# A token stage with a deeper pipeline, earlier inputs and full-array dummy products, in a two-layer audio transformer with a mixture of experts

**Trace summary.** One profiled execution on the slowest core, in us unless ns is written; L12 is line 12 of the kernel. 1 busy time (PEld: TensorE's weight loads), 2 busy tenths in 40 slices (PEclk: granted clock), 3 DMA queues, 4 the chain that ended last, 5 costly groups with the idle time before them and its releaser, 6 DMA issues.

```text
span 1751.2 us, 39959 instructions
## 1 busy us (share of the span) xinstructions
PE 1653.5 (94%) x15510; PEld 1363.5 (78%) x15511; DVE 839.3 (48%) x2254; ACT 650.5 (37%) x1860; POOL 385.5 (22%) x433
## 2 busy tenths in 40 slices
PE   3989999999999999999987999999978999989998
PEld 1468888888888788888856999999856777757676
DVE  1335555554555567777663222222226666633312
ACT  1245555555555444344411333332212333322221
POOL 0011110110111244666551000000144554101110
PEclk9999999999999999999998999999969999989997
DMA  9000000000000200010015445545430101000000
GB/s 284 0 1 1 1 1 1 1 1 1 1 2 1 103 9 2 26 30 22 20 45 168 174 168 179 172 170 179 150 112 20 37 22 35 1 13 17 25 18 4
DMA packets 51643, 97.14 MB, mean 55 GB/s; under 512 B 13763, under 2 KB 38000, under 8 KB 50448
## 3 DMA queue, kind: packets, MB, share of 16 engines
q1 hardware_dynamic: 39220, 82.77, 14.1%
q0 software_dynamic: 12288, 12.44, 2.6%
HBM read 78.01 MB, written 16.88 MB: 54 GB/s over the span
## 4 chain that ended last, share of the span: by engine, by line
PE 84%; issue 5%; POOL 4%; DVE 3%; DMA 2%; SPq 1%; ACT 1%; POOLq 0%; ACTq 0%; DVEq 0%
PE ps L591 76%; PE ps L690 3%; DMA region<-in_wo 1%; PE ps L547 1%; POOL rstd L1884 1%; DVE region L1540 1%; PE ps L798 1%; DVE stats L1371 1%; PE ps L845 1%; POOL region L1909 0%; PE ps L548 0%; PE ps L927 0%; POOL xn L1899 0%; PE ps L969 0%; PE ps L753 0%
## 5 line engine op out<-in xcount | busy, mean ns | idle before, releaser
L591 PE MATMUL ps<-region 32*125 32x125 f32 (+9 forms) x8848 | 785.9, 295 | 13.2 <-ACT region L1140 3.7
L591 PEld LDWEIGHTS ps<-region 32*125 32x125 f32 (+8 forms) x8848 | 679.3, 172 | 108.9 <-issue 63.0
L591 PE MATMUL ps<-xTa,region 96*128 96x125 f32 (+2 forms) x1120 | 269.4, 323 | 3.3 <-DVE region L1802 1.7
L591 PE MATMUL ps<-xTb,region 96*128 96x125 f32 (+2 forms) x1120 | 252.0, 308 | 0.0
L591 PEld LDWEIGHTS ps<-xTa,region 96*128 96x128 f32 (+1 forms) x1120 | 170.8, 190 | 54.2 <-issue 42.2
L591 PEld LDWEIGHTS ps<-xTb,region 96*128 96x128 f32 (+1 forms) x1120 | 175.5, 191 | 23.1 <-issue 23.1
L1883 POOL TENSOR_TENSOR rstd<-mv,cst 125x4 f32<-125x4 f32 x48 | 9.5, 197 | 762.9 <-DVE mv L1375 750.9
L1280 ACT ACTIVATE region<-ps 128x768 f32<-128x768 f32 x70 | 56.7, 810 | 224.9 <-PE ps L591 224.9
L1140 ACT ACTIVATE region<-ps,mneg 125x125 f32<-125x125 f32 x384 | 135.0, 384 | 5.7 <-DVE mneg L1421 5.7
L1147 ACT COPY region<-ps 125x375 f32<-125x375 f32 x128 | 54.2, 475 | 179.9 <-PE ps L690 179.9
L405 POOL TENSOR_TENSOR nudge<-cst 1x1 f32<-1x1 f32 x102 | 18.7, 183 | 461.0 <-DMA expert_rows<-region 333.3
(11 more groups left out here) (224 smaller groups left out, 2288.1 us busy)
## 6 DMA issues: line engine op xcount, KB each, us to landing
region<-in_m SPq DMA_DIRECT2D x73, 576.0 KB, 3.7
region<-routed_rows SPq DMA_DIRECT2D x74, 96.0 KB, 2.8
expert_rows<-region SPq DMA_DIRECT2D x70, 96.0 KB, 2.2
region<-in_m SPq DMA_DIRECT2D x1, 4608.0 KB, 13.9
region<-in_a SPq DMA_DIRECT2D x1, 3840.0 KB, 18.7
region<-in_a SPq DMA_DIRECT2D x1, 2880.0 KB, 9.8
out<-region SPq DMA_DIRECT2D x8, 357.0 KB
region<-in_frames SPq DMA_DIRECT2D x1, 1562.5 KB
```

The lines of the kernel that those rows point to most:

```text
L591: return nc.tensor.matmul(o, lhsT, rhs, start=first, stop=last)
```

**Starting point.**

| what | before |
|---|---|
| median of 3 runs | 1760.03 us (1754.18 to 1760.44) |
| time of the profiled execution | 1753.1 us |
| its span in the trace | 1751.2 us |
| TensorE (PE) busy | 1653.5 us, 94% of the span |
| TensorE weight loads (PEld) busy | 1363.5 us, 78% |
| VectorE (DVE) busy | 839.3 us, 48% |
| ScalarE (ACT) busy | 650.5 us, 37% |
| GpSimd (POOL) busy | 385.5 us, 22% |
| mean granted TensorE clock | 0.974 |

**Reference program.**

```python
x = frames * window                                   # 32 clips, 125 frames of 100 samples
f = rfft(x);  power = f.real**2 + f.imag**2           # 51 bins
h = log(power @ mel.T + 1e-6) @ dct.T @ w_proj + b_proj    # 40 mels, 13 coefficients, 192 columns
h = h + attention0(layernorm(h))      # 12 heads of 64; heads scaled by sums of reattn_weights
h = h + routed_layer(h)               # attention of 12 heads of 16, then top 2 of 8 experts
h = h + attention1(layernorm(h))      # 6 heads of 32
h = h + last_layer(h)                 # dense rows and 5 small experts for 6 class rows
```

**Patch.**

- The token stage is unrolled, with two buffers for spectrum, power and logarithm and more PSUM banks: two spectra are made ahead, and the rows of group g-1 are made in the round of group g. The waits are those of the buffers.
- The loads are put in a new order: the small token weights, the frames in four pieces (1, 1, 2 and 4 groups), a few early constants, the bias, the weights of the first attention, and then everything else. The remaining constants have a semaphore of their own, waited for ahead of the second part of the kernel.
- The column sums, the scaling of the output weights and the copy of `region` move behind or into the later rounds of the stage.
- Normalization of the first four clips, the transposes of two clips, and the first keys, queries and values stand inside rounds 1 to 7.
- ScalarE makes one exponential of a single element after the last logarithm.
- Products of zeros with zeros (128 x 128 weights, 192 columns), whose results nobody reads, are added on TensorE: 6 at the start, 10 in round 0, 2 in each of rounds 1 to 4, and 6 after the first scores.

```diff
--- before.py
+++ after.py
 FJ = FF // 128
 E = 8
 TOKENS = CLIPS * T
+PIECES = [(0, 1), (1, 2), (2, 4), (4, GROUPS)]
 REGION = TOKENS + 128
 TILES = (2 * TOKENS - E) // 128 + E
...
             (w_l2[0:DA, 0:576], w_l2[0:DB, 576:1152], [w_l2[:, 1152:1344], w_l2[:, 1344:1536]]),
         ]
 
-        frames = region3[0:FRAME, 0:TOKENS]
-        spectrum = region3[0:2 * BINS, 5000:5000 + GT]
-        power = region3[0:2 * BINS, 4000:4000 + GT]
-        logmel = region3[0:MELS, 4500:4500 + GT]
+        frames = region3[0:FRAME, 6100:6100 + TOKENS]
+        spectrum = region3[0:2 * BINS, 10100:10100 + 2 * GT].rearrange("p (b t) -> p b t", b=2)
+        power = region3[0:2 * BINS, 11100:11100 + 2 * GT].rearrange("p (b t) -> p b t", b=2)
+        logmel = region3[0:MELS, 12100:12100 + 2 * GT].rearrange("p (b t) -> p b t", b=2)
         melw = smallw[0:2 * BINS, 0:MELS]
...
 
         @block.sync
         def _(sp):
-            sp.dma_start(cst[:, :], A["consts"]).then_inc(s_const, 16)
-            sp.dma_start(melw, A["melw"]).then_inc(s_tokw, 16)
+            early = cols["before"][0]
+            def frames_piece(k):
+                a, b = (GT * g for g in PIECES[k])
+                sp.dma_start(frames[:, a:b], A["frames"][:, a:b]).then_inc(s_frames[k], 16)
             sp.dma_start(dct, A["dct"]).then_inc(s_tokw, 16)
             sp.dma_start(wproj, A["wproj"]).then_inc(s_tokw, 16)
             sp.dma_start(dft, A["dft"]).then_inc(s_tokw, 16)
-            sp.dma_start(frames, A["frames"]).then_inc(s_frames, 16)
-            sp.dma_start(rows[:, :], A["rows"].partition_broadcast(128)).then_inc(s_cols, 16)
+            sp.dma_start(melw, A["melw"]).then_inc(s_tokw, 16)
+            frames_piece(0)
+            sp.dma_start(cst[:, 0:early], A["consts"][:, 0:early]).then_inc(s_const, 16)
+            frames_piece(1)
+            sp.dma_start(rows[:, 0:D], A["rows"][:, 0:D].partition_broadcast(128)).then_inc(s_brow, 16)
+            frames_piece(2)
+            frames_piece(3)
+            sp.dma_start(w0a, A["w0a"]).then_inc(s_w0, 16)
+            sp.dma_start(w0b, A["w0b"]).then_inc(s_w0, 16)
             sp.dma_start(colsm[:, 0:46], A["cols"]).then_inc(s_cols, 16)
             sp.dma_start(region1[:, 0:384], A["reat"]).then_inc(s_reat, 16)
             sp.dma_start(region1[:, 384:384 + 26], A["anchor"]).then_inc(s_anc, 16)
-            sp.dma_start(w0a, A["w0a"]).then_inc(s_w0, 16)
-            sp.dma_start(w0b, A["w0b"]).then_inc(s_w0, 16)
-            sp.dma_start(region2[:, 4608:5760], A["wo0"]).then_inc(s_w0, 16)
+            sp.dma_start(rows[:, D:2 * D + 768],
+                         A["rows"][:, D:2 * D + 768].partition_broadcast(128)).then_inc(s_cols, 16)
+            sp.dma_start(region2[:, 4608:5760], A["wo0"]).then_inc(s_wo, 16)
+            sp.dma_start(cst[:, early:ncols], A["consts"][:, early:ncols]).then_inc(s_late, 16)
             sp.dma_start(w_l1[:, :], A["w1"]).then_inc(s_w1, 16)
...
             def mm(o, lhsT, rhs, first=True, last=True):
                 return nc.tensor.matmul(o, lhsT, rhs, start=first, stop=last)
 
-            pe.wait_ge(s_const, 16)
+            pe.wait_ge(s_setp, 1)
+            for k in range(6):
+                mm(ps[:, 2, 0:D], zeros[:, 0:128], zeros[:, :])
             pe.wait_ge(s_tokw, 64)
-            mm(ps[0:MELS, 7, 0:D], dct, wproj).then_inc(s_comb, 1)
-            pe.wait_ge(s_set, 1)
-            mm(ps[:, 6, 0:6], const("pair"), column(HSC, 6)).then_inc(s_hsum, 1)
-            pe.wait_ge(s_set, 2)
-            pe.wait_ge(s_frames, 16)
             def spectra(g):
-                mm(ps[0:2 * BINS, 0, 0:GT], dft, frames[:, bass.ds(g * GT, GT)]).then_inc(s_dft, 1)
-            def tokens(g, more):
+                k = [i for i, (a, b) in enumerate(PIECES) if a <= g < b][0]
+                pe.wait_ge(s_frames[k], 16)
+                wait(pe, s_pow, g - 1)
+                mm(ps[0:2 * BINS, g % 2, 0:GT], dft, frames[:, g * GT:(g + 1) * GT]).then_inc(s_dft, 1)
+            def mel(g):
                 pe.wait_ge(s_pow, g + 1)
-                mm(ps[0:MELS, 1, 0:GT], melw, power).then_inc(s_mel, 1)
-                if more:
-                    spectra(g + 1)
+                wait(pe, s_log, g)
+                mm(ps[0:MELS, 6, 0:GT], melw, power[:, g % 2, :]).then_inc(s_mel, 1)
+            def tokens(g):
+                pe.wait_ge(s_combd, 1)
                 pe.wait_ge(s_log, g + 1)
                 wait(pe, s_hid, g)
                 for b in range(NB):
-                    last = mm(ps[0:T, 2 + b // 2, (b % 2) * D:(b % 2 + 1) * D],
-                              logmel[:, b * T:(b + 1) * T], combined)
+                    last = mm(ps[0:T, 4 + b // 2, (b % 2) * D:(b % 2 + 1) * D],
+                              logmel[:, g % 2, b * T:(b + 1) * T], combined)
                 last.then_inc(s_tok, 1)
 
-            spectra(0)
-            tokens(0, True)
-            with pe.Fori(1, GROUPS - 1) as g:
-                tokens(g, True)
-            tokens(GROUPS - 1, False)
+            def head_sums():
+                pe.wait_ge(s_set, 1)
+                mm(ps[:, 6, 0:6], const("pair"), column(HSC, 6)).then_inc(s_hsum, 1)
 
             def first_layer():
 
                 wo = wo0
                 taken = dict(k=c_ke, q=c_qe, v=c_ve)
 
+                mm(ps[0:MELS, 7, 0:D], dct, wproj).then_inc(s_comb, 1)
+                spectra(0)
+                spectra(1)
+                pe.wait_ge(s_const, 16)
                 def rows_turned(c):
 
...
                         last = mm(ps[0:T, 7, 256:256 + D], OT0[:, c % 2, j, :], wo[:, j, :], j == 0, j == 5)
                     last.then_inc(c_y, 1)
 
-                rows_turned(0)
-                keys(0)
-                queries(0)
-                values(0)
-                rows_turned(1)
-                keys(1)
-                queries(1)
+                def full_array(n, bank):
+                    for _ in range(n):
+                        mm(ps[:, bank, 0:D], zeros[:, 0:128], zeros[:, :])
+                for g in range(GROUPS):
+                    mel(g)
+                    if g == 0:
+                        full_array(10, 2)
+                    elif g <= 4:
+                        full_array(2, 2)
+                    if g + 2 < GROUPS:
+                        spectra(g + 2)
+                    if g == 5:
+                        rows_turned(1)
+                    if g:
+                        tokens(g - 1)
+                    if g == 4:
+                        rows_turned(0)
+                    if g == 5:
+                        pe.wait_ge(s_w0, 32)
+                        keys(0)
+                        queries(0)
+                    if g == 6:
+                        values(0)
+                        keys(1)
+                    if g == 7:
+                        queries(1)
+                tokens(GROUPS - 1)
+                pe.wait_ge(s_pow, GROUPS)
                 scores_of(0)
+                pe.wait_ge(s_log, GROUPS)
+                head_sums()
+                pe.wait_ge(c_xe, 2)
+                full_array(6, 7)
                 for s in range(HALVES):
...
         @block.scalar
         def _(act):
             act.wait_ge(s_const, 16)
-            with act.Fori(0, GROUPS) as g:
+            def log_of(g):
                 act.wait_ge(s_mel, g + 1)
-                nc.scalar.activation(logmel, ps[0:MELS, 1, 0:GT], ACT.Ln,
+                wait(act, s_tok, g - 1)
+                nc.scalar.activation(logmel[:, g % 2, :], ps[0:MELS, 6, 0:GT], ACT.Ln,
                                      bias=const("tiny", MELS)).then_inc(s_log, 1)
 
...
                     nc.scalar.copy(OT0[:, c % 2, 3 * p:3 * p + 3, :].rearrange("p m t -> p (m t)"),
                                    ps[:, 6, 0:3 * T]).then_inc(c_oc, 1)
 
-                queries_taken(0)
+                for g in range(GROUPS):
+                    log_of(g)
+                    if g == 5:
+                        act.wait_ge(s_cols, 32)
+                        queries_taken(0)
+                nc.scalar.activation(nudge[0:1, 6:7], const("tiny", 1), ACT.Exp)
                 queries_taken(1)
...
             V = nc.vector
 
 
-            dve.wait_ge(s_cols, 32)
-            dve.wait_ge(s_reat, 16)
-            dve.wait_ge(s_anc, 16)
-            for t in range(2):
-                c = 384 + 13 * t
-                prod = region1[:, 424 + 8 * t:430 + 8 * t]
-                ch.after(V.tensor_tensor(prod, region1[:, c:c + 6], region1[:, c + 6:c + 12], ALU.mult))
-                ch.after(V.tensor_reduce(mx[:, 0, t:t + 1], prod, AX.X, ALU.add))
-                V.tensor_tensor(column(ANC + t), mx[:, 0, t:t + 1], region1[:, c + 12:c + 13], ALU.mult)
-            V.tensor_reduce(column(HSC, 6), region1[:, 0:384].rearrange("p (j c) -> p j c", j=6),
-                            AX.X, ALU.add).then_inc(s_set, 1)
-            dve.wait_ge(s_comb, 1)
-            V.tensor_copy(combined, ps[0:MELS, 7, 0:D]).then_inc(s_set, 1)
```

(101 more changed lines are left out.)

**Forecast.** TensorE was taken to bound nearly all after the first scores at 105.45 us, which the change leaves alone. From 11 us, 25 + 7 + 7 + 4 + 3 put them at 57, 48 earlier, plus 2: 1709 us, range 1697 to 1732.

**Outcome.** The kernel now needs 2.9% less time.

| what | before | after |
|---|---|---|
| median of 4 runs | 1757.11 us (1752.65 to 1760.44) | 1704.74 us (1700.15 to 1710.40) |
| profiled execution / its span | 1753.1 / 1751.2 us | 1710.4 / 1708.6 us |
| TensorE busy | 1653.5 us, 94% | 1647.9 us, 96% |
| mean granted TensorE clock | 0.974 | 0.966 |

The ratio is 0.9705, with a 95% interval of 0.9662 to 0.9748: the kernel is faster by 52 us. TensorE's busy time hardly moved as a whole. Up to the third scores of the first attention it fell from 76.6 to 58.2 us, dummies included: in the old stage TensorE was busy as well, only slowly.

A forecast was written before the change was run, and what follows sets the result against it.

The forecast's parts named there:

- warm start: After the first scores of the first attention: a warm start with the exponential table already loaded gives 2 us more.
- What the start saves: First 105 us, before the first attention's first scores: what is saved there should reach the kernel's end almost whole.
- accident of order: Ahead of the token stage: 23.49 us waiting for an unneeded transfer, as VectorE scales output weights before squaring the first spectrum.
- The order of the transfers: At the start: loading small weights and first frames first puts first spectra at 7 us, pipeline at about 11, against 32.37.
- The stage runs at the low clock: Token stage: products run at 1.2 GHz, a group taking 3.81 + 2.92 us; array-filling dummies should bring 2.4 GHz early.
- The sum to the first scores: From the pipeline's start at 11 us, the high-rate terms put the first scores at 57 us, 48 earlier than before.
- 25 (groups): Token stage at the high rate: about 25 us for the rest of eight groups.
- 7 (dummies): Token stage at the high rate: 7 us for 18 dummies, 2.92/4 each, halved.
- 7 (projections and turns): Before the first scores, at the high rate: 7 us for projections and turns that took 12.5.
- 4 (slow beginning): Start of the pipeline: 4 us for the slow beginning.
- 3 (waits): Between the pipeline's start and the first scores: 3 us of waits.
- The bad case: Token stage if the clock stays low: 50 + 13 + 12.5 + 3 from 11, so 90 us, a gain of only 16.

**Why the prediction was right, point by point.**

The forecast was 1709 us with a range of 1697 to 1732; the median is 1704.74. That the sum came so close is partly luck: it had the first scores 48 us earlier and 2 more from a warm start, with nothing lost behind them. The first scores came 56 us earlier, and some of that was lost again.

*What the start saves reaches the end nearly whole: right in the median, less so in the profiled run.* The first scores came 56.3 us earlier (105.45 to 49.12 us), and this lead was 57.6 us at the end of the first attention. The median of the kernel gained 52.4 us. The profiled run, the slowest of four, kept 42.6: 9 us went at the turn to the second attention, where the granted clock stood at 0.50 for 20.5 us, and 6 behind it. In all its clock stood at 0.50 for 30.6 us more than before behind the third scores, and half of that is 15.3. The forecast had no term for this.

*The 23.49 us wait for the output weights, which VectorE scales ahead of the stage, is an accident of order: right, but not alone.* With the scaling alone moved behind the stage, the first spectrum waited until 19.42 us for the frames, and the kernel gained only 8.7 us. With the frames in pieces, the first spectrum stands at 5.94 us. The order of the transfers, which the forecast credited, hardly mattered: with the old order kept, and the frames in pieces, the kernel took 1705.0 us.

*The stage runs at the low clock and full-array dummies raise it: right.* The dummies alone, put into the kernel before, made it 26.6 us faster, with groups of 4.2 us in place of 6.6. The rest of the change alone, without dummies, made it 33.7 us faster by the median, with the stage still at the low rate in its trace. At the first scores the two parts add up: 24.4 and 31.8 us make 56.2, and 56.3 were measured for both together. In the time of the kernel they would make 60, and 52 were measured; the 15 us that the profiled run lost behind the third scores are what a trace shows of this difference. One of the four runs without dummies took 1693.9 us, less than any of the changed kernel (1700.2 to 1710.4); the forecast has no case for a stage that comes to the high level by itself, and no trace shows whether this one did.

The forecast did not say which of the dummies raise the level. In the changed kernel's trace the clock rose at 10.6 us, before the ten of round 0, and with only the eight of rounds 1 to 4 left out the kernel took 1698.3 us. Whether the six at the start would do alone was not run; with the old order of loads the clock rose behind these six at 5.3 us, fell again from 8.7 to 15.5, and came back while the ten ran.

*The sum to the first scores: 57 us forecast, 49.1 measured.* From the start of the pipeline at 11 us the terms were 25 (groups), 7 (dummies), 7 (projections and turns), 4 (slow beginning) and 3 (waits). From 11.0 us on there was no slow beginning left, as the first six dummies and the first spectra had used the low rate before that, and TensorE was busy in all of the 38.1 us up to the first scores. The dummies cost 5.9 us: 3.4 for the ten of round 0 (11.02 us to the next product) and 2.5 for the eight later ones (the first scores came that much earlier without them). This leaves 32.2 us for groups, projections and turns, as the forecast's 32. The two terms for slowness and waits were the mis-sized ones: 7 forecast, about nothing measured.

*Two more microseconds from a warm start, with the exponential table already loaded: the number is near, the reason is not.* From the first to the third scores the lead grew from 56.3 to 57.6 us. The table load of 1.28 us did move ahead of the first scores (106.46 us before, 45.81 after). But from the first to the second scores the lead did not grow: they are 4.63 us apart before and 4.96 after, where VectorE adds the last group's bias rows in between. The growth lies between the second and the third scores, 8.29 us apart before and 6.65 after. Before, the granted clock stood at 0.50 there for 3.4 us (111.2 to 114.6), behind a wait of 3.70 us; after, with six dummies in that wait, it stayed up. That the dummies kept it up is likely, but no run leaves out these six alone.

*The bad case, a clock that stays low, was priced at 90 us for the first scores.* With dummies of 32 by 32 weights, which left the level low, they came at 84.4 us and the kernel took 1741.5 us, outside the forecast range. With no dummies at all, the median of 1722.6 us still lies inside it. So a low level alone did not break the range; a low level with dummies to pay for did.

The main cause of the 52 us is thus the token stage's end, 56 us earlier, from two parts of like size. One, 24.6 us, is TensorE at its high level through the stage (first scores at 73.7 us without dummies, 49.1 with). The other, 31.8 us, is a stage that starts at 6 us on the first piece of its frames and hides the first normalization, a wait of 7.64 us before, behind later groups (105.45 to 73.7 without any dummy). How the second part divides between its pieces is read from rows; of them, only moving the scaling was run by itself.

**What to carry to other kernels.**

When a stage shows TensorE fully busy, compare the duration of one product with the same form, or the same columns, elsewhere in the trace: a factor of two says that the stage is at the low level, whatever the busy share says. The clock column of a profile reads 1.00 ahead of the first change on record, so that there it says nothing. Full-array products in a wait that exists anyway can lift a whole stage of narrow products, as they did here (26.6 us in the kernel before); test how few are enough, because each costs its time once the clock is up (0.17 to 0.19 us an instruction here). Removing one wait only shows the next one, so look for what lands next (here, one big transfer) before pricing it.

**What the runs showed of the hardware.**

Of the three products of a group in the token stage, one has weights of 100 by 102, the others of 102 by 40 and 40 by 125. In the kernel before they ran back to back for 48 us, with TensorE busy in all of it, at the durations of the 1.2 GHz level. The clock column of the stretches reads 1.00 there, but the first change of the clock on record in that trace is a rise at 104.3 us, and the column gives 1.00 wherever no change is on record yet. The records themselves agree with the durations: that rise falls where a pair of 96-row products goes from 0.63 to 0.39 us, and with dummies alone the first rise on record is at 29.5 us, inside the dummies. The Trainium skill's page "TensorE: Matmul & The Clock Gate" (Part 1: The HAM clock gate) states that activity releases the throttle and that the gate follows how busy the engine has been. For full-array products the traces agree: in the kernel before with dummies alone, 32 instructions of them took 0.235 us each on average, against 0.176 where the level was high from their beginning, and all of the stage behind them ran at the high rate. For the stage's own products they differ: 48 us of them, and as many dummies of 32 by 32 weights as there are full-array ones in the changed kernel, left the level low, and here the measurement decides. The same page of the Trainium skill warns that records of the clock have been unreliable (Seeing it yourself, the HAM trace caveats); no run here shows this, as the records agree with the durations wherever there is one.

Once up, the level held through the stage's own products: with no dummies between the groups they ran at the high rate from 14.3 us to the first projections at 33.4, with four short transposes among them. It did not hold through every wait: with the old order of loads the clock fell at 8.7 us, behind a wait of 1.73 us, and in the kernel before with dummies alone it fell from 84.1 to 90.9 us, behind a wait of 3.71 us at the second scores. And without any dummies one run of four took 1693.9 us against 1722 to 1724; that the level was high in it is inferred from the time, as no trace of that run exists.
